# A small language tower on one core: embedding by indirect gathers, a layernorm's normalisation in one VectorE instruction a half, and another order of the jobs in an attention step

### What does this kernel compute?

```python
levels = scan(step, 0, (opens, closes))               # 0 .. 3, nesting of brackets
out = cw[0] * adaptive + cw[1] * prec_emb[prec_ids] * op_mask * 0.2 \
    + cw[2] * level_emb[levels] * 0.15 + cw[3] * multiscale * 0.1 + cw[4] * symbol_table[tok]
h = out                                               # (16, 256, 256)
x = layernorm(h)
q, k, v = split(x @ w_qkv.T)                          # 16 heads of 16
q_f, k_f = elu(q @ proj) + 1, elu(k @ proj) + 1       # 64 features a head
kv = k_f.T @ v
attn = (q_f @ kv) / (q_f . sum(k_f) + 1e-8)
x = layernorm(x + attn @ w_out.T + b_out) * gamma + beta
x = layernorm(x + gelu(x @ w1.T + b1) @ w2.T + b2) * gamma + beta
h = h + x
h = h + quantised_gated_ffn(layernorm(h))
```

### What does the change do?

The symbol, level and precedence parts are summed into one table of four levels by 256 rows. GpSimd builds it, SyncE stores it to DRAM, and GpSimd fetches each half row of tokens by an indirect DMA with an index of 256 times the level plus the token. Rows 0 and 1 are gathered plainly and VectorE adds the positions; for the other rows a DMA first spreads the position table over `h_all`, and the gather adds to it. The gathers of rows 2 to 15 stand at the ends of steps 0 to 3 (2, 3, 4 and 5 rows, two gathers each). The first normalisation leaves ScalarE for one VectorE instruction a half. In a step the jobs of TensorE, ScalarE, VectorE and GpSimd take another order, the splits of three weights move, one of three reduction terms of the sine argument goes, and some small loads are issued by ScalarE. The diff is cut: what is left out is the setup's reordering and the same moves on TensorE and ScalarE.

```diff
-        JOBS = (("x1T", 1, "x1T_lo", 1, 1), ("embed", 0, "h0", 1, 1), ("attn0", 3, "an", 2, 1), ("attn1", 3, "an", 2, 2),
-                ("k", 1, "k_hi", 1, 1), ("aT", 3, "aT_lo", 1, 1), ("q", 1, "q_hi", 1, 1), ("kv", 2, "kv_lo", 1, 1),
+        JOBS = (("x1T", 1, "x1T_lo", 1, 1), ("", 0, None, 0, 0), ("k", 1, "k_hi", 1, 1), ("attn0", 3, "an", 2, 1),
+                ("attn1", 3, "an", 2, 2), ("q", 1, "q_hi", 1, 1), ("aT", 3, "aT_lo", 1, 1), ("kv", 2, "kv_lo", 1, 1),
...
+            for n in range(NL):
+                sp.wait_ge(sem("level_tab"), n + 1)
+                sp.dma_start(tab_dram[n * 2 * P:(n + 1) * 2 * P, :].rearrange("(c p) d -> p c d", p=P),
+                             level_tab[:, :, n, :]).then_inc(sem("tab_out"), 16)
...
+                    for n, (lo, hi) in enumerate(POS_PARTS):
+                        load(h_all[:, lo * NT * D:hi * NT * D].rearrange("p (s n) -> p s n", s=hi - lo),
+                             pos.rearrange("p k d -> p (k d)").unsqueeze(1).to_broadcast([P, hi - lo, NT * D]),
+                             f"pos_in{n}")
...
-                    dst = job_bank(t, u, "embed")
-                    after(pe, "onehot", 2 * s + 2)
-                    for k in range(NT):
-                        for n, (c, hl) in enumerate(((0, 0), (0, 1), (1, 0), (1, 1))):
-                            pe.matmul(dst[:, k * D:(k + 1) * D], onehot[:, c, k * P:(k + 1) * P],
-                                      tab_hl[:, hl, c, :], start=(n == 0), stop=False)
-                        for hl in range(2):
-                            mm = pe.matmul(dst[:, k * D:(k + 1) * D], identh[:, :], pos_hl[:, hl, k, :],
-                                           start=False, stop=(hl == 1))
-                    mm.then_inc(sem("embed_mm"), 1)
...
-                    after(act, "embed_mm", s + 1)
-                    A(h_all[:, ds(t * (NT * D), NT * D)], bank_of(u, "embed")[:, :], ACT.Copy, scale=1.0 / TABLE_UP
-                      ).then_inc(sem("h0"), 1)
...
-                    after(act, "nmr1", s + 1)
-                    after(act, "x1T_mm", s - 1)
-                    after(act, "xr", s - 1)
-                    for k in range(NT):
-                        A(x1r[u][:, k, :], h_all[:, ds(t * (NT * D) + k * D, D)], ACT.Identity,
-                          scale=rstd[:, 0, k:k + 1], bias=nmr[:, 0, k:k + 1]).then_inc(sem("x1"), 1)
...
-            def compare(s, u):
-                if live(s, B):
-                    after(dve, f"tok_in{u}", landed(s, u, 3))
-                    after(dve, "embed_mm", s)
-                    for c in range(2):
-                        TS(onehot[:, c, :], tokb[:, u, c, :], cols[:, 2 + c:3 + c], None, ALU.is_equal
-                           ).then_inc(sem("onehot"), 1)
...
+                s = t - 4
+                if live(s, B):
+                    after(dve, "y", s + 1)
+                    for k in range(NT):
+                        ins = dve.bn_stats(stats[:, 1, k, :], y[:, k, :])
+                    ins.then_inc(sem("bn2"), 1)
+                s = t - 4
+                if live(s, B):
+                    dve.wait_ge(sem("setup_done"), 1)
+                    after(dve, "bn2", s + 1)
+                    for k in range(NT):
+                        ins = dve.bn_aggr(mv[:, 1, k, :], stats[:, 1, k, :])
+                    ins.then_inc(sem("ag2"), 1)
+                s = t - 4
+                if live(s, B):
+                    after(dve, "ag2", s + 1)
+                    TS(veps[:, 1, :], mv[:, 1, :, 1], EPS_LN, None, ALU.add).then_inc(sem("veps2"), 1)
+                s = t - 1
+                if live(s, B):
+                    after(dve, "x1T_hi", s + 1)
+                    after(dve, "v_mm", s)
+                    TT(x1T[1], bank_of(u, "x1T")[:, :].rearrange("p (c n) -> p c n", c=DC), x1T[0], ALU.subtract
+                       ).then_inc(sem("x1T_lo"), 1)
                 s = t - 3
                 if live(s, B):
                     after(dve, "kv_hi", 2 * s + 2)
...
                         ins = STT(out=kv_hl[1][r, :, d], in0=kvb[r, :, 0:HV], scalar=KV_DOWN, in1=kv_hl[0][r, :, d],
                                   op0=ALU.mult, op1=ALU.subtract)
                     ins.then_inc(sem("kv_lo"), 1)
-                s = t - 4
-                if live(s, B):
-                    after(dve, "y", s + 1)
-                    for k in range(NT):
-                        ins = dve.bn_stats(stats[:, 1, k, :], y[:, k, :])
-                    ins.then_inc(sem("bn2"), 1)
-                s = t - 4
-                if live(s, B):
-                    dve.wait_ge(sem("setup_done"), 1)
-                    after(dve, "bn2", s + 1)
-                    for k in range(NT):
-                        ins = dve.bn_aggr(mv[:, 1, k, :], stats[:, 1, k, :])
-                    ins.then_inc(sem("ag2"), 1)
-                s = t - 4
-                if live(s, B):
-                    after(dve, "ag2", s + 1)
-                    TS(veps[:, 1, :], mv[:, 1, :, 1], EPS_LN, None, ALU.add).then_inc(sem("veps2"), 1)
                 s = t - 2
                 if live(s, B):
                     features(0, kfeat[u], "kexp", "kfeat", s)
-                s = t - 1
-                if live(s, B):
-                    after(dve, "x1T_hi", s + 1)
-                    after(dve, "v_mm", s)
-                    TT(x1T[1], bank_of(u, "x1T")[:, :].rearrange("p (c n) -> p c n", c=DC), x1T[0], ALU.subtract
-                       ).then_inc(sem("x1T_lo"), 1)
-                s = t - 2
-                if live(s, B):
-                    features(1, kfeat[u], "kexp", "kfeat", s)
                 s = t - 4
                 if live(s, B):
                     after(dve, "rstd2", s + 1)
                     after(dve, "yn", NT * s)
                     STT(out=nmr[:, 1, :], in0=mv[:, 1, :, 0], scalar=-1.0, in1=rstd[:, 1, :], op0=ALU.mult, op1=ALU.mult
                         ).then_inc(sem("nmr2"), 1)
+                s = t
+                if live(s, B):
+                    dve.wait_ge(sem("setup_done"), 1)
+                    if isinstance(t, int) and t < FIRST:
+                        after(dve, f"emb_in{t}", 16 * NT)
+                        hs = h_all[:, t * NT * D:(t + 1) * NT * D]
+                        named(TT(hs, hs, pos.rearrange("p k d -> p (k d)"), ALU.add), "h0")
+                    elif isinstance(t, int) and t < 5:
+                        after(dve, f"emb_in{t}", 16 * NT)
+                    for k in range(NT):
+                        ins = dve.bn_stats(stats[:, 0, k, :], h_all[:, ds(t * (NT * D) + k * D, D)])
+                    ins.then_inc(sem("bn1"), 1)
+                s = t - 2
+                if live(s, B):
+                    features(1, kfeat[u], "kexp", "kfeat", s)
                 s = t - 3
                 av = [bank_of(u, f"attn{k}")[:, 0:H * HV].rearrange("p (h d) -> p h d", d=HV) for k in range(NT)]
                 if live(s, B):
...
                 s = t - 3
                 if live(s, B):
                     after(dve, "aT_mm", s)
+                    if not isinstance(t, int):
+                        after(dve, "bn1", t + 1)
                     for k in range(NT):
                         after(dve, "zinv", 2 * s + k + 1)
                         TT(an[:, k, :].rearrange("p (h d) -> p h d", d=HD), av[k][:, :, 0:HD],
                            zinv[:, k, :].unsqueeze(2).to_broadcast([P, H, HD]), ALU.mult).then_inc(sem("an"), 1)
                 s = t
                 if live(s, B):
-                    dve.wait_ge(sem("setup_done"), 1)
-                    after(dve, "h0", s + 1)
-                    for k in range(NT):
-                        ins = dve.bn_stats(stats[:, 0, k, :], h_all[:, ds(t * (NT * D) + k * D, D)])
-                    ins.then_inc(sem("bn1"), 1)
-                s = t
-                if live(s, B):
-                    dve.wait_ge(sem("setup_done"), 1)
-                    after(dve, "bn1", s + 1)
+                    if isinstance(s, int):
+                        after(dve, "bn1", s + 1)
                     for k in range(NT):
                         ins = dve.bn_aggr(mv[:, 0, k, :], stats[:, 0, k, :])
                     ins.then_inc(sem("ag1"), 1)
...
                 s = t
                 if live(s, B):
                     after(dve, "rstd1", s + 1)
-                    after(dve, "x1", NT * s)
-                    STT(out=nmr[:, 0, :], in0=mv[:, 0, :, 0], scalar=-1.0, in1=rstd[:, 0, :], op0=ALU.mult, op1=ALU.mult
-                        ).then_inc(sem("nmr1"), 1)
+                    after(dve, "x1T_mm", s - 1)
+                    after(dve, "xr", s - 1)
+                    for k in range(NT):
+                        TS(x1r[u][:, k, :], h_all[:, ds(t * (NT * D) + k * D, D)], mv[:, 0, k, 0:1], rstd[:, 0, k:k + 1],
+                           ALU.subtract, ALU.mult).then_inc(sem("x1"), 1)
                 s = t - 3
                 if live(s, B):
                     after(dve, "aT_hi", s + 1)
...
```

(152 more changed lines are left out.)

126 lines of the change are left out of this document (41 added, 85 removed).

### What did one profiled run look like?

How to read it: one execution, slowest core, us unless ns; L and a number is a source line. 1 busy time by engine, 2 the same in 40 slices (tenths; PEclk the granted TensorE clock), 3 DMA queues, 4 the chain that set the end, 5 groups by cost and what they waited for, 6 DMA issues and landing times.

```text
span 636.0 us, 15764 instructions
## 1 busy us (share of the span) xinstructions
PE 491.2 (77%) x5930; PEld 380.1 (60%) x5930; DVE 503.2 (79%) x1067; ACT 368.4 (58%) x565; POOL 297.4 (47%) x254
## 2 busy tenths in 40 slices
PE   0075898888888888875797799999999168783876
PEld 0054776777777777664687688898988023331433
DVE  8846887888888887674468889989998649997896
ACT  1436877777667777565435574464643258766630
POOL 2010466666666666562544446555565312210463
PEclk9997999999999999778799899999999669997797
DMA  5240000000000100000040000000000000000123
GB/s 137 57 161 18 19 24 25 21 20 17 16 16 16 49 0 3 1 19 18 1 162 19 18 34 18 26 24 16 33 2 2 1 1 0 0 0 2 59 73 132
DMA packets 17450, 19.99 MB, mean 31 GB/s; under 512 B 2389, under 2 KB 14466, under 8 KB 17410
## 3 DMA queue, kind: packets, MB, share of 16 engines
q1 hardware_dynamic: 17410, 19.46, 9.5%
HBM read 11.05 MB, written 4.21 MB: 24 GB/s over the span
## 4 chain that ended last, share of the span: by engine, by line
DVE 31%; PE 30%; issue 16%; ACT 12%; POOL 8%; DVEq 1%; DMA 1%; SPq 0%; ACTq 0%; POOLq 0%
PE bank L408 20%; DVE work L1048 6%; PE bank L689 3%; POOL rstd L1378 3%; PE bank L668 3%; DVE work L1311 3%; ACT work L807 3%; POOL work L1400 2%; DVE stats L1072 2%; POOL work L1397 2%; DVE work L1092 1%; DVE work L1065 1%; ACT work L752 1%; ACT work L835 1%; DVE pmax L1293 1%
## 5 line engine op out<-in xcount | busy, mean ns | idle before, releaser
L1378 POOL TENSOR_TENSOR rstd<-veps,mhalf 128x2 f32<-128x2 f32 x64 | 45.2, 714 | 114.6 <-DVE veps L1136 56.7
L408 PE MATMUL bank<-work,hid_w 128*128 128x256 f16 x768 | 88.3, 276 | 10.1 <-DVE work L1247 10.1
L1048 DVE SCALAR_TENSOR_TENSOR work<-work,bank 128x1024 f32<-128x1024 f32 x64 | 77.7, 1216 | 13.8 <-ACT work L733 12.8
L408 PEld LDWEIGHTS bank<-work,hid_w 128*128 128x128 f16 x768 | 75.8, 99 | 20.8 <-DVE work L1247 8.1
L835 ACT ACTIVATE work<-bank,b_c 128x256 f32<-128x256 f32 x128 | 51.8, 468 | 61.9 <-PE bank L408 61.9
L408 PE MATMUL bank<-hid_w,work 128*128 128x256 f16 x768 | 86.3, 273 | 0.0
L408 PEld LDWEIGHTS bank<-hid_w,work 128*128 128x128 f16 x768 | 75.2, 98 | 8.5
L408 PE MATMUL bank<-work,wqkv_hl 128*128 128x256 f16 x384 | 50.3, 284 | 14.7 <-DVE work L1092 14.7
L1174 DVE TENSOR_TENSOR work<-work 128x1024 f16<-128x1024 f32 x32 | 40.9, 1278 | 24.9 <-ACT work L840 24.8
L408 PEld LDWEIGHTS bank<-work,wqkv_hl 128*128 128x128 f16 x384 | 37.9, 102 | 21.9 <-DVE work L1092 16.0
L689 PE MATMUL bank<-wdT,x_all 128*128 128x256 bf16 x192 | 36.4, 332 | 17.9 <-DVE x_all L1338 10.0
(11 more groups left out here) (204 smaller groups left out, 1187.2 us busy)
## 6 DMA issues: line engine op xcount, KB each, us to landing
work<-x_all SPq DMA_DIRECT2D x16, 256.0 KB, 2.3
out_h<-x_all SPq DMA_DIRECT2D x7, 512.0 KB, 2.9
tokb<-in_x SPq DMA_DIRECT2D x16, 128.0 KB
tokb<-in_x SPq DMA_DIRECT2D x16, 122.0 KB
x_all<-in_w1T SPq DMA_DIRECT2D x1, 1024.0 KB, 5.1
x_all<-in_w2T SPq DMA_DIRECT2D x1, 1024.0 KB, 7.6
h_all<-in_wqkvT SPq DMA_DIRECT2D x1, 768.0 KB, 7.4
work<-in_w_down SPq DMA_DIRECT2D x1, 704.0 KB, 7.9
```

The costliest lines, as they stand in the source:

```text
L408: mm = pe.matmul(dst, lhs[a], rhs[b], start=first and n == 0, stop=last and n == 2)
L1048: STT(out=f, in0=f, scalar=1.0, in1=bank2[k][:, :], op0=ALU.min, op1=ALU.max).then_inc(sem(name), 1)
L1378: pool.tensor_tensor(rstd[:, (n - 1) % 2, :], veps[:, (n - 1) % 2, :], mhalf[:, :], ALU.pow).then_inc(sem(f"rstd{n}"), 1)
```

### How long did it take before?

| what | value |
|---|---|
| median of three runs | 637.59 us (637.56 to 638.01) |
| the profiled execution | 637.83 us, span 636.0 us, mean granted clock 0.929 |
| busy TensorE, VectorE, ScalarE, GpSimd | 491.2, 503.2, 368.4, 297.4 us |
| chain that ended last | DVE 31%, PE 30%, issue 16%, ACT 12%, POOL 8% |
| setup ends (last VectorE job of it) | about 30.4 us |

### What happened to the run time?

Change in run time: +3.1%.

The changed kernel took 657.86 us (median of 4 runs, 655.93 to 658.74) beside 637.80 us for the kernel before: a ratio of 1.031 (95% interval 1.0286 to 1.0334), 20 us slower. The prediction was 613.

A forecast was written before the change was run, and what follows sets the result against it. No engine was taken as full; waiting in a ring of in-order engines bounds the steady steps. Steps -24 us, start -6 and gathers +5 sum to -25 us, 613 us; range 603 to 628 in 8 cases of 10.

The forecast's parts named there:

- GpSimd's idle time of 5.3 us: GpSimd's idle time per attention step (busy 17.9 of 50 us), which the gathers of steps 2 and 3 were said to overrun.
- the settled steps: Steady attention steps, some 14 from 90 to 295 us: 1.7 us of each 14.85 to go, -24 us.
- the price of the gathers: GpSimd, steps 2 and 3: eight and ten gathers at an assumed 1 us each overrun its idle time, +5 us.
- The case the prediction gave for slower: Steps 0 to 3: gathers of 2.5 us or more cost GpSimd 70 us against some 25 idle; slower had chance 0.09.
- its 650 us: Whole kernel: time it ends near if gathers hold GpSimd 2.5 us or more, with the steps' gain included.
- The start: First steps: no embedding on TensorE, no table split, two weight splits leave step 1 for 3 and 4; -6 us.
- The waits: VectorE's two waits, 4.1 us on ScalarE and 3.3 on GpSimd over 3.37 steps, 2.2 us a step, get other work.
- near 12 us: Steady attention steps: where TensorE and VectorE both stand after 1.7 us of the 14.85 goes.
- The exchange of two comparisons and a product for two normalisations: VectorE, attention steps: loses two comparisons of 0.35 us and a 0.16 us product, gains two normalisations; about even.

### Why was the prediction wrong?

**The main cause: the gathers' time on GpSimd.** The prediction assumed 1 us a gather, took GpSimd's idle time of 5.3 us off the block of each of steps 2 and 3, and put the price at 5 us (its own terms give 2.7 and 4.7, which is 7.4). A gather held GpSimd for 1.55 us with 0.30 us before the next, 1.86 us in all; the eight of step 2 and the ten of step 3 made blocks of 14.5 and 20.1 us. With the 28 gathers of steps 0 to 3 left out the kernel took 629.6 us instead of 657.9: they cost 28 us. With a fill of GpSimd in each one's place, and no data moved, it took 650.2, and the 7.7 us it gained match the 7.4 us by which the fills of those two steps were shorter. Of the 45 us between the 613 predicted and the 657.9 measured, 23 lie here (28 for 5) and 17 in the settled steps (7.3 for 24, below).

**The step that failed first was the price of the gathers, in its size and in the idle time taken off it.** The size: 1 us was assumed, which no row had shown, and 1.86 measured. With the measured blocks the same subtraction gives 24 us for the two steps (14.5 and 20.1, less 5.3 each), and 25.5 showed: the way from row 2's to row 4's low part of the transposed input, a mark on VectorE, took 62.3 us with the gathers and 36.7 without. That the subtraction comes so near is luck, because the idle time took in hardly any of the gathers. GpSimd runs its jobs in order, and the blocks stood at the end of a step, ahead of the root that the next layernorm needs. On the chain that ended last both blocks stand from end to end, 34.7 of the 62.3 us. Of the 27.6 left 2.2 are the second of the moved weight splits, and the other 25.4 are only 2.7 less than the 28.1 that these two steps took with neither the gathers nor the moved splits. The rest of what did not show is the first of these splits with the slower products behind it, 6.6 us: on the chain when the gathers are gone, beside a block when they are there. And one row of gathers, 3.7 us, would have fitted into the idle time of a step: put at the same place in each of ten steps it lengthened a step by 3.2 us, and the kernel took 655.0 us. With the same gathers behind the first root of the step, where GpSimd had waited 2.5 us for ScalarE, it took 641.4, and a step was still 1.6 to 2.9 us longer. The case the prediction gave for slower, GpSimd held too long by the gathers, was the mechanism that came. Its 2.5 us a gather was not needed to pass its 650 us, since the settled steps gave 7 us and not 24.

**The start.** Six microseconds were expected from no embedding, no table split and two weight splits moved from step 1 to steps 3 and 4. At row 2 the changed kernel was 8.7 us ahead. But moved work is not removed work: without the gathers, the two steps from row 2 to row 4 still took 36.7 us instead of 28.7, with 4.4 and 2.2 us of splits on the chain and TensorE's products behind the first of them 2.2 us longer. Putting the splits back into step 1 cut these two steps to 28.1 us and lengthened the way from row 0 to row 1 by 5.8. The prediction named the move and counted only its gain.

**The settled steps.** 1.7 us of 14.85 were to go, in 14 steps; 0.87 went, and only about ten steps are settled, so 7.3 us came from row 5 to row 15 instead of 24. The waits did go: they had been 2.2 us a step on VectorE. But VectorE, which the prediction put near 12 us (and read as busy 83% before, where its window of 50 us has 40.04, 80%), is busy 13.22 us a step (52.87 in four), 94% of the time. The exchange of two comparisons and a product for two normalisations was even, as expected. What the prediction had no term for is that three VectorE jobs stand still beside GpSimd's, longer than before: the two additions of the layernorms' epsilon and the query's low part, 1.3 us a step together. In the changed kernel the second layernorm's addition starts at 209.83 and ends at 210.51, when GpSimd's subtraction of 208.35 to 210.48 is done; alone it takes 0.17 us. With both additions left out of the attention steps, the step fell from 13.98 to 13.29 us and the kernel by some 7 us. Of these 0.69 us, 0.17 is the addition's own work and 0.51 what it had grown by, so 0.51 of the missing 0.83 is shown; the query's low part, longer by 0.27 us a step, was not tried by itself.

The Trainium skill (SBUF — State Buffer, Who interferes with whom) has the two engines share a pair of ports which one instruction holds to its end: a VectorE tensor_scalar can need it, and one with two inputs in SBUF contends with a GpSimd instruction that reads SBUF. The traces agree with the waiting: 0.17 us became 0.68, and 0.68 became 4.17 beside two GpSimd subtractions. That the ports are the reason no run here shows.

**TensorE's clock.** From 100 to 120 us, beside the second block, TensorE was busy less than half of the time, and its granted clock was 0.57 of full speed, between its levels of 1.2 and 2.4 GHz, instead of 1.00 in the settled steps. The waiting makes itself a little dearer in this way: the 72 products right behind the block took 6.33 us instead of 4.00. With nothing gathered, but the first weight split ahead of them, they took 6.20 us in one step and 5.16 in the next, so little of the 28 us is this: the step from row 4 to row 5 took 16.3 us with the gathers and 15.2 without. What it adds inside the two steps was not separated.

### What carries over to other kernels?

An engine's idle time in a ring of in-order queues is not free room: here 3.7 us of new work a step, with 4.4 us idle, cost 3.2 us at the end of the step, and 1.6 to 2.9 even where the engine had waited for a later job. When a change moves work to another step, price it there too. Before a new order is priced by busy time, look at which small instructions of VectorE end just when a GpSimd instruction ends: here the better overlap of the two lengthened them.

### What did the runs show of the hardware?

- An accumulating indirect gather of 128 rows of 1 KB held GpSimd for 1.55 us, with 0.30 us before the next; the four plain ones at the start took 0.95 to 1.51 us. The data landed 8.3 us after the issue (median of all 32).
- A VectorE addition on 128x2 numbers took 0.17 us alone and up to 0.92 us beside GpSimd's operations on two tensors, and a subtraction of 128x512 took 0.68 us alone and 4.17 us beside two of GpSimd.
- A GpSimd fill of 128x1640 words took 1.51 us, so it could stand in for a gather with no transfer at all.
- The same 72 TensorE products of a step took 4.00 us at a granted clock of 1.00 and 5.2 to 6.3 us in steps whose granted clock was 0.80 to 0.89.
